# Expert tiles of pads first, rows and results laid out by partition, and folds of w2 moved into the tail of the first attention

## The edit

- The list of tile numbers in the constants is reversed, so that tiles of spare pads come first in the table. A new small table NW says for each of the first three tiles what the semaphore "whole" must have reached before it is loaded: a tile of pads needs what is there from the start of the stage, a real one what GpSimd adds after all scatters and stored pads have landed. The spare rows get a semaphore of their own.
- A partition of XG now takes two rows that lie side by side in DRAM, where it took two rows 128 apart. A token's place in the result is numbered by partition, so that a partition of O reads one contiguous stretch for each part.
- Fold 5 moves behind the last centring job of the first attention, and folds 6 and 7 behind the last logits; the last output job "a" moves ahead of a transpose job of the routing. GpSimd does the gate, the roots and the last variance's root ahead of the scatters there.

```diff
--- before.py
+++ after.py
@@ -169,6 +169,8 @@
         VAR = sb("VAR", [P, 2, TPB])
         RR = sb("RR", [P, 2, NT])
         MR = sb("MR", [P, NT])
+        NWF = sb("NWF", [P, DEPTH])
+        NW = sb("NW", [P, DEPTH], I32)
         MEAN = sb("MEAN", [P, NT])
         half32 = sb("half32", [P, 2, TPB])
         RT = sb("RT", [P, 5, TPB, EXPERTS])
@@ -385,7 +387,7 @@
         for at, T in (("statistics after", 27), ("roots", 28), ("normalise", 28), ("fx", 28), ("fa", 29), ("choose", 29), ("fc", 30)):
             A_ROUTE[3, at] = T
         A_ROUTE[4, "statistics after"] = 31
-        FOLDS = {28: (0, 1, 2), 29: (3, 4), 30: (5, 6, 7)}
+        FOLDS = {28: (0, 1, 2), 29: (3, 4)}
         EARLY = GROUP + 1
 
         def a_route(T, at):
@@ -425,7 +427,8 @@
             return jobs
 
         LAST = PARTS - 1
-        DRAIN = [("cen", LAST), ("var", LAST), ("b", LAST), ("fx", 4, 0), ("a", LAST), ("fa", 4, 0), ("fa", 4, 1), ("fc", 4, 0)]
+        DRAIN = [("cen", LAST), ("fold", 5), ("var", LAST), ("b", LAST), ("a", LAST), ("fx", 4, 0), ("fa", 4, 0), ("fa", 4, 1),
+                 ("fold", 6), ("fold", 7), ("fc", 4, 0)]
         A_ORDER = [j for T in range(FIRST_STEP, LAST_STEP) for j in a_jobs(T)] + DRAIN
         A_JOB = {j: at for at, j in enumerate(A_ORDER)}
         BY_SCALAR = ("xt", "k", "q", "v0", "v1", "g", "cen", "rot", "fold", "b2")
@@ -499,13 +502,13 @@
                 for part in range(3):
                     for g in a_route(T, f"scatter{part}"):
                         scatter(e, g, part, 3)
+            a_gate_o(e, LAST)
+            roots(e, 4)
+            a_o_rstd(e, LAST)
             scatter(e, 3, 0, GROUP)
-            roots(e, 4)
-            a_gate_o(e, LAST)
             scatter(e, 3, 1, GROUP)
-            a_o_rstd(e, LAST)
+            roots(e, 5)
             scatter(e, 3, 2, GROUP)
-            roots(e, 5)
             scatter(e, 3, 3, GROUP)
             scatter(e, 4)
 
@@ -540,7 +543,9 @@
                     if j in A_SREAD:
                         a_scalar_read(e, j)
             a_copy_o(e, LAST)
-            a_scalar_read(e, ("cen", LAST))
+            for j in DRAIN:
+                if j in A_SREAD:
+                    a_scalar_read(e, j)
             route_tanh(e, 4)
 
         def a_copy_o(e, n):
@@ -645,8 +650,8 @@
             a_vector_read(e, ("var", LAST))
             a_vector_read(e, ("b", LAST))
             route_normalise(e, 4, 0)
+            a_vector_read(e, ("a", LAST))
             a_vector_read(e, ("fx", 4, 0))
-            a_vector_read(e, ("a", LAST))
             a_read(e, "a", LAST)
             route_statistics(e, 5)
             route_variances(e, 5)
@@ -1097,8 +1102,10 @@
                 def mark(name, total):
                     return Mark(count(name), k * total)
                 self.k = k
-                self.w1, self.pads = mark("w1_loaded", 32), mark("pads_stored", 16 * (EXPERTS + 1))
+                self.w1, self.pads = mark("w1_loaded", 32), mark("pads_stored", 16 * EXPERTS)
                 self.tiles = mark("tile_table_ready", 1)
+                self.spare = mark("spare_pads_stored", 16)
+                self.whole = mark("rows_whole", 1)
 
                 self.ends = mark("ends_ready", 1)
                 self.b2row, self.b2bank, self.b2read = mark("b2_row_loaded", 16), mark("b2_spread", 2), mark("b2_copied", 1)
@@ -1123,20 +1130,18 @@
                 e.dma_start(W1[:, :, 0:DF], I["w1"]).then_inc(self.w1.sem, 16)
                 e.dma_start(W1[:, :, DF:DF + FC], I["b1T"]).then_inc(self.w1.sem, 16)
 
-                e.dma_start(routed[EXPERTS * REGION:EXPERTS * REGION + SPARE, :], I["pads"][EXPERTS * TILE:EXPERTS * TILE + SPARE, :]).then_inc(self.pads.sem, 16)
+                e.dma_start(routed[EXPERTS * REGION:EXPERTS * REGION + SPARE, :], I["pads"][EXPERTS * TILE:EXPERTS * TILE + SPARE, :]).then_inc(self.spare.sem, 16)
                 e.dma_start(w2r[:, :, :], w2f).then_inc(w2_ready, 16)
                 a_read(e, "b2", 0)
                 e.dma_start(b2row[:, :, :], b2r[:, :]).then_inc(self.b2row.sem, 16)
                 self.tiles.wait(e, 1)
-                self.pads.wait(e, 16 * (EXPERTS + 1))
+                self.spare.wait(e, 16)
                 self.w1.wait(e, 32)
-                for n in range(3):
-                    e.wait_ge(r_scattered[n], 16 * r_rows(self.base + self.count, n))
 
                 def load(tile, k):
                     x = e.value_load(EI[0:1, tile], min_val=0, max_val=EXPERTS - 1)
                     row = e.value_load(RI[0:1, tile], min_val=0, max_val=EXPERTS * REGION + SPARE - TILE)
-                    e.dma_start(XG[:, k, :, :], routed[bass.ds(row, TILE), :].rearrange("(a p) c -> p a c", p=P)).then_inc(self.load[k].sem, 16)
+                    e.dma_start(XG[:, k, :, :], routed[bass.ds(row, TILE), :].rearrange("(p a) c -> p a c", p=P)).then_inc(self.load[k].sem, 16)
                     e.dma_start(WT1[:, k, :], W1[:, bass.ds(x, 1), :].rearrange("p a c -> p (a c)")).then_inc(self.load[k].sem, 16)
 
                 def stored(i, k):
@@ -1144,7 +1149,11 @@
                     e.sem_inc(self.back[k].sem, 1)
                 turns = NTILES // DEPTH
                 for k in range(DEPTH):
+                    rows = e.value_load(NW[0:1, k:k + 1], min_val=1, max_val=3)
+                    e.wait_ge(self.whole.sem, rows)
+                    pass_wait(e)
                     load(slice(k, k + 1), k)
+                e.wait_ge(self.whole.sem, self.k + 2)
 
                 def following(i, k):
 
@@ -1175,12 +1184,18 @@
                 for i in range(BATCH):
                     for part, (first, last) in enumerate(result_parts(i)):
                         e.dma_start(O[:, first:last, :, :].rearrange("p t k c -> p t (k c)"),
-                                    placed[2 * P * first:2 * P * last, :].rearrange("(t p k) c -> p t (k c)", p=P, k=2)).then_inc(self.oload[gates_before(i) + part].sem, 16)
+                                    placed[2 * i * SEQ:2 * (i + 1) * SEQ, :].rearrange("(p t k) c -> p t (k c)", p=P, k=2)[:, first - i * TPB:last - i * TPB, :]).then_inc(self.oload[gates_before(i) + part].sem, 16)
 
             def gpsimd(self, e):
+                if self.k == 0:
+                    e.sem_inc(self.whole.sem, 1)
                 e.wait_ge(self.begin, 1)
                 for g in self.routes:
                     scatter(e, g)
+                for n in range(3):
+                    e.wait_ge(r_scattered[n], 16 * r_rows(self.base + self.count, n))
+                self.pads.wait(e, 16 * EXPERTS)
+                e.sem_inc(self.whole.sem, 1)
                 with e.Fori(0, NTILES // DEPTH) as i:
                     for k in range(DEPTH):
                         self.ready.wait(e, i, k)
@@ -1284,6 +1299,8 @@
                 st(e.tensor_tensor(HOT[:, :, :], HOT[:, :, :], START[:, :].unsqueeze(1).to_broadcast([P, NTILES, EXPERTS + 1]), ALU.mult))
                 st(e.tensor_reduce(RJ[:, :], HOT[:, :, :], AX.X, ALU.add))
                 st(e.scalar_tensor_tensor(out=RJ[:, :], in0=number, scalar=float(TILE), in1=RJ[:, :], op0=ALU.mult, op1=ALU.add))
+                st(e.tensor_scalar(NWF[:, :], EJ[:, 0:DEPTH], float(EXPERTS), float(self.k + 1), ALU.is_lt, ALU.add))
+                st(e.tensor_copy(NW[:, :], NWF[:, :]))
                 st(e.tensor_scalar(EJ[:, :], EJ[:, :], float(EXPERTS - 1), None, ALU.min))
                 st(e.tensor_tensor(HOT8[:, :, :], EJ[:, :].unsqueeze(2).to_broadcast([P, NTILES, EXPERTS]),
                                    of(T_NAME, EXPERTS).unsqueeze(1).to_broadcast([P, NTILES, EXPERTS]), ALU.is_equal))
@@ -2268,9 +2285,9 @@
     c["blk"] = (h[:, None] == h[None, :]).astype(np.float32)
     c["inv"] = (1.0 / np.arange(TAYLOR, 0, -1)).astype(np.float32)
     c["thr"] = np.repeat(THETA * 2.0 ** np.arange(SQUARINGS), NROT).astype(np.float32)
-    c["tok"] = 2 * (np.arange(NT)[None, :] * P + np.arange(P)[:, None]).astype(np.float32)
+    c["tok"] = 2 * (np.arange(NT)[None, :] // TPB * SEQ + np.arange(P)[:, None] * TPB + np.arange(NT)[None, :] % TPB).astype(np.float32)
     c["tri"] = (np.arange(P)[:, None] < np.arange(P)[None, :]).astype(np.float32)
-    c["tab"] = np.concatenate([np.arange(EXPERTS + 1) * REGION, np.arange(MAXT) * TILE, np.arange(NTILES), np.arange(EXPERTS + 1)]).astype(np.float32)
+    c["tab"] = np.concatenate([np.arange(EXPERTS + 1) * REGION, np.arange(MAXT) * TILE, np.arange(NTILES)[::-1], np.arange(EXPERTS + 1)]).astype(np.float32)
     pads = np.zeros((EXPERTS * TILE + SPARE, ROW), np.float32)
     pads[:, P:P + EXPERTS] = 2 * NT * P + np.arange(len(pads))[:, None]
     c["pads"] = pads
```

## What the kernel has to compute

```python
x = x + attn_a(layernorm(x))          # chunked linear attention, gated, 16 heads
x = x + ffn(layernorm(x))
x = x + attn_b(layernorm(x))          # softmax attention with ALiBi bias
x = x + ffn(layernorm(x))

def ffn(x, ...):                      # E = 8 experts, K = 2, D = 128, DF = 512
    residual = x
    xn = layernorm(x) * ln_g + ln_b
    abel = gelu(xn @ abel_w + abel_b)
    tw, ti = top_k(xn @ gate_w_moe + gate_b_moe, K)
    tw = softmax(tw)
    wdense = sum(tw[..., None] * onehot(ti), axis=2)
    h = gelu(einsum('bsd,edf->besf', xn, w1) + b1)
    eo = einsum('besf,efd->besd', h, w2) + b2
    moe = einsum('besd,bse->bsd', eo, wdense)
    rot = expm(gens[0]) @ expm(gens[1]) @ expm(gens[2])
    nonabel = moe @ rot
    g = sigmoid(concatenate([abel, nonabel], -1) @ mix_w + mix_b)
    return residual + abel * (1 - g) + nonabel * g
```

## Baseline

| | us or share |
|---|---|
| median of 3 runs | 1364.65 (1364.21 to 1366.47) |
| the profiled execution | 1368.49, its span 1366.6 |
| granted TensorE clock, mean | 0.916 |
| TensorE matmul busy | 1102.0 us, 81% |
| VectorE busy | 786.6 us, 58% |
| ScalarE busy | 761.8 us, 56% |
| GpSimd busy | 398.8 us, 29% |

### Profiler output for the unedited kernel

The page is one execution under the profiler, slowest core; times in us unless marked ns, Lnnn a source line. Parts: engine busy times, 40 slices in busy tenths (PEclk is TensorE's granted clock), DMA queues, the critical chain, the costliest instruction groups (busy, mean ns, idle before and its releaser), DMA issues. The chain is left out here.

```text
span 1366.6 us, 26362 instructions
## 1 busy us (share of the span) xinstructions
PE 1102.0 (81%) x8218; PEld 640.3 (47%) x8219; DVE 786.6 (58%) x2391; ACT 761.8 (56%) x1155; POOL 398.8 (29%) x387
## 2 busy tenths in 40 slices
PE   4898887862888983689999999999999863889880
PEld 2566555551777872222333233323333322778770
DVE  3768778765466546764345545554444534556446
ACT  2232222115454540478999888988899882454540
POOL 3223362754244442011001104110400522344431
PEclk9999898875899996799999999999999985999995
DMA  7010000126333335433300321032100134333336
GB/s 237 2 50 1 10 27 4 63 68 224 113 126 129 112 130 152 65 48 109 108 1 1 114 105 36 1 113 104 36 1 1 36 124 136 118 123 122 118 101 196
DMA packets 79051, 114.99 MB, mean 84 GB/s; under 512 B 14672, under 2 KB 53872, under 8 KB 78000
## 3 DMA queue, kind: packets, MB, share of 16 engines
q1 hardware_dynamic: 65888, 89.26, 20.1%
q0 software_dynamic: 9088, 20.00, 4.3%
q10 hardware_dynamic: 3984, 4.55, 1.7%
HBM read 56.39 MB, written 39.08 MB: 70 GB/s over the span
## 5 line engine op out<-in xcount | busy, mean ns | idle before, releaser
L2061 PE MATMUL pairC<-EX,V9b 128*9 128x512 f32 x2048 | 273.7, 607 | 4.5 <-DVEq L1988 2.0
L1189 POOL DMA_INDIRECT placed<-YG,DTI x156 | 152.4, 977 | 229.4 <-DVE YG L1318 197.6
L1734 ACT ACTIVATE EX<-pairA 128x1024 f32<-128x1024 f32 x171 | 179.0, 1047 | 21.2 <-DVE pairA L1947 14.1
L1734 ACT ACTIVATE EX<-pairJ 128x1024 f32<-128x1024 f32 x171 | 178.9, 1046 | 20.9 <-DVE pairJ L1947 14.6
L1734 ACT ACTIVATE EX<-pairB 128x1024 f32<-128x1024 f32 x170 | 177.9, 1046 | 21.7 <-DVE pairB L1947 17.2
L936 POOL DMA_INDIRECT routed<-XNR,DI x128 | 125.8, 982 | 194.5 <-DVE XNR L1072 159.6
L1422 PE MATMUL pairC<-w2r,HT 128*128 x1248 | 154.7, 277 | 3.9 <-issue 3.1
L1422 PEld LDWEIGHTS pairC<-w2r,HT 128*128 128x128 f32 x1248 | 149.3, 192 | 12.8 <-issue 10.2
L1214 ACT ACTIVATE XGT<-pairJ,lnbT,lngT 128x256 f32<-128x256 f32 x78 | 44.0, 564 | 146.0 <-PE pairJ L1405 146.0
L1255 ACT ACTIVATE HT<-pairA,WT 128x256 f32<-128x256 f32 x208 | 85.3, 471 | 60.8 <-PE pairA L1412 60.5
L1412 PE MATMUL pairA<-XGT,WT 128*128 128x256 f32 x416 | 102.7, 391 | 0.0
(11 more groups left out here) (360 smaller groups left out, 2059.5 us busy)
## 6 DMA issues: line engine op xcount, KB each, us to landing
WT<-W SPq DMA_DIRECT2D x78, 258.0 KB, 2.4
XG<-routed SPq DMA_DIRECT2D x78, 144.0 KB, 2.3
O<-placed SPq DMA_DIRECT2D x6, 1056.0 KB, 10.0
QB<-spreadQ SPq DMA_DIRECT2D x12, 512.0 KB
KAb<-spreadK SPq DMA_DIRECT2D x12, 512.0 KB
spreadQ<-QS SPq DMA_DIRECT2D x9, 512.0 KB, 5.0
spreadK<-QS SPq DMA_DIRECT2D x9, 512.0 KB, 5.1
W<-in_w_dram SPq DMA_DIRECT2D x2, 2048.0 KB, 8.6
```

Of the source, the lines that this page charges most:

```text
L1189: e.indirect_dma_start(out=placed, out_offset=bass.IndirectOffsetOnAxis(ap=DTI[:, k, a:a + 1], axis=0), in_=YG[:, k, a, :], in_offset=None ...
L1734: e.activation(EX[:, N % 6, :], pairs3[N % 3][:, :], ACT.Exp).then_inc(b_exp, 1)
L2061: last = e.matmul(bank[6 + U % 2][PART * r:PART * r + D + 1, :], VB[:, i % 2, g, R * s + r, :], EX[:, (2 * T + r // 2) % 6, 512 * (r % 2): ...
```

## Forecast, written ahead of the run

The prediction took the kernel as latency-bound where the change acts, with TensorE waiting for rows at each expert stage's opening. Openings 13 + tail 8 + row loads 3 + result loads 1 = 25 us, 1364.65 to 1340 us, range 1330 to 1352.

## Timing with the edit

Change in run time: -1.4%.

The changed kernel takes 1349.63 us in the median of 4 runs (1347.07 to 1353.1), the kernel before 1365.56 (1364.21 to 1368.73). The ratio is 0.9862, with a 95% interval of 0.9833 to 0.9891: faster by 16 us between the medians, by 19 us by the ratio.

The account below looks back on a forecast made before the run.

Parts of the forecast that it names:

- The openings: Opening of each expert stage: pad tiles loaded before scatters land, issued 7.5 us sooner; 6.5 us each, 13 in all.
- The tail: End of the first attention: folds moved and GpSimd's work reordered bring table and scatters some 8 us sooner.
- The layout: Expert stages: halved row-load packets, 0.1 us less weight-load wait in 26 turns, 3 us; result loads 1 us.
- crowding: Stage openings: stores of pads and scatters share the DMA engines with the early loads; 1 us allowed.
- the folds at their busy time of 4 us: First attention's tail: fold matmuls ahead of the last chunk; 16 of 24 in step 30 take 2.9 us, all about 4.
- GpSimd's order: First attention's tail: scatters and a product delay the last variance's root, 294.30 to 299.58; moving them brings the table forward.
- The slower case: Later folds hold back W1 and w2, early loads, pads and scatters crowd; both stages open later, about 1370 us; slower 0.03.

## Looking back

### Why the prediction was right in its main cause, and its gain 6 to 9 us too large

The prediction was 1340 us, 25 us under the kernel before, in a range of 1330 to 1352; measured were 1349.63 us and a gain of 16 us between the medians, 19 by the ratio of 0.9862. So the time lies at the upper end of the range. The main cause of the gain is the one that was named first: tiles of pads are loaded before the scatters have landed. With the tile numbers alone put back in their old order the ratio to before was 0.9920 and the openings took 14.75 and 14.22 us from table to first w1 matmul, where the changed kernel took 9.97 and 9.56. That is 9.4 us of the gain. The tail of the first attention gives 5.4 to 6.5 us, the layout 2 to 3. Together that is 17 to 19 us, which fits the 18.3 that the two traces differ by outside of code that the change doesn't touch.

**The openings, forecast 6.5 us each, measured 4.8 and 4.7.** The prediction let the first load leave 7.5 us sooner and took off 1 us for crowding. The step that failed put the first load at the end of the table. The trace of the changed kernel shows that SyncE needs 2.45 us from the start of the table's last cast to the issue (three reads of table entries stand between, each with its checks), and in the kernel before the load had been 8.09 us behind the cast: 5.6 us gained, not 7.5. Then the load met the stores of pads: from issue to first transpose 4.40 us in place of 3.22 (and 2.71 from there to the first w1 matmul in place of 3.17). With the stores held back until after the first load it took 3.39, so the stores are the cause of 1 us of it. The prediction had named the crowding and allowed 1 us for it, which was the right size; what was too high was the 7.5 that it started from. The DMA engines' sharing is also what the Trainium skill has in "DMA: Bandwidth & Descriptors", section "Queues, rings and completion order": an engine takes turns, packet by packet, between the queues that have work for it. By that rule a load beside stores from another queue lands later, and the trace agrees with 4.40 against 3.39 us.

**The tail, forecast 8 us, measured 5.4 to 6.5.** From the last state update to the first tile table the two kernels with the old tail took 49.70 and 50.82 us, the four with the new one 43.79 to 44.90. The step that failed took the folds at their busy time of 4 us. With only the folds put back, the stretch grew by 2.1 to 2.7 us, and with the folds moved and the old order of GpSimd it was 3.5 us under the old tail. The reason is TensorE's clock. Ahead of the last chunk TensorE waits 2.8 to 2.9 us for a state update, and during this wait or up to 1.5 us behind it the granted clock falls from 1.00 (2.4 GHz) to 0.50 (1.2 GHz) in all eight traces. In the kernel before, what came next was the folds: 24 fold matmuls in 4.6 us (282.83 to 287.41), then 1.08 us for the chunk's value matmuls. With the folds moved away the chunk takes their place: 1.94 us for the same value matmuls and 2.08 for the output product that took 1.16. So 1.8 us of the gain went back to the slow clock, which stayed with what was left. In the three other profiled kernels with the new tail the same two groups took 3.5 to 3.8 us together, so the loss was 1.3 to 1.8 us. The granted clock shows it in the answer for two stretches of the changed kernel (us; busy time and instructions of TensorE, its weight loads, VectorE, ScalarE and GpSimd; granted clock; DMA share; GB/s).

```profile
280.00:293.00 13.00, 10.10 (x103) 8.47 (x103) 10.22 (x42) 1.27 (x3) 2.42 (x3) 0.74 0.05 18
293.00:303.00 10.00, 5.99 (x48) 5.26 (x46) 8.15 (x38) 1.56 (x4) 7.81 (x7) 1.00 0.14 49
```

The same two stretches of the kernel before:

```profile
280.00:293.00 13.00, 8.90 (x79) 7.78 (x79) 8.14 (x31) 3.48 (x6) 2.12 (x3) 0.87 0.16 61
293.00:303.00 10.00, 6.67 (x31) 6.15 (x31) 6.48 (x23) 0.00 (x0) 8.76 (x8) 0.52 0.12 38
```

The mean clock around the chunk is 0.74 against 0.87. How long it stayed low there differed between executions, 6.8 us in this one and 3.4 in the kernel before, but also 3.4 us in two others with the new tail; the chunk met it in all of them. Behind the chunk the mean clock is 1.00 against 0.52, but there TensorE is busy for 6 us of 10 and most of the chain is VectorE's and GpSimd's, so the fast clock buys less than the slow one costs. The Trainium skill ("TensorE: Matmul & The Clock Gate", section "Part 1: The HAM clock gate (the "warmup" mystery)") says that the low clock is the default and that activity releases it; the trace agrees, as the value matmuls behind a wait of 2.9 us take 1.94 us and behind busy folds 1.08.

**GpSimd's order** went as forecast, which was that taking the scatters and a product from ahead of the last variance's root brings the table forward: the root starts 1.6 us behind the variance, no longer 5.4, and the order alone is worth 3.1 to 3.8 us, where the forecast leaves some 4 for it. That the two changes add up was tested (47.02 and 47.36 us with one of them, 50.82 with neither, 44.3 in the mean with both). A term of 0.4 us a stage was left out of the forecast: the two new operations of VectorE that say which of the first tiles may be loaded early stand ahead of the table.

**The layout, forecast 3 us from the row loads and 1 from the result loads, measured 2 to 3 and nothing.** The size of the 3 nearly came out, the mechanism did not, so that is in part luck. The weight load behind the row load was said to land 0.1 us sooner; its median went from 2.4 to 2.5 us, and with the old layout put back it is 2.5 too. What got shorter is the issue of the row load on SyncE's queue, from 0.38 to 0.34 us, which fits a turn of three tiles that is 0.1 us shorter; that one makes the other is argued, not tested. With the old layout alone put back, eleven turns in the middle took 146.4 us in each stage, against 145.3 and 145.5 in the mean with the new one, 2 us for both. In stage 1 the first and last tiles add up to 1 us more: 169.37 us from first to last w1 matmul against 166.87 to 167.63. Between the two traces that stretch shrank by 1.5 and 2.1 us, but the second stage of the kernel before was slow by 2 us that the old layout alone doesn't bring back, and the changed kernel lost time at its last tile. The 0.4 us between the last weighted tile and the first result used is not the layout: four kernels with the new layout took 9.31 to 9.45 us there, the one with the old layout 9.36.

**The slower case**, in which late folds hold back W1 and w2, did not come: the load of W1 left only at 307.00, behind the store of the last fold, although the stage could begin at 302.35, but it had landed at 317.8, well ahead of the table at 330.35, and both openings took nearly the same time from table to first w1 matmul (9.97 and 9.56 us). The row of b2, queued behind these loads, did make TensorE wait 5.07 us in stage 1; its product was there before VectorE wanted it.

### What to carry to other kernels

Work that depends on nothing (here tiles of pads) can fill a pipeline while the last writes land; price it by what the load's own issue and landing still cost after the new release, not by the whole wait that falls away. Look at who else holds the queue of the engine that must read the first result: the same stores that slowed the load by 1 us kept TensorE waiting for 7.46 us when they stood between the first transpose and its reader. And work moved off a stretch in which TensorE's clock is low is worth less than its busy time, since the low clock then falls on what comes next: here 4.6 us of matmuls moved away gave 2.1 to 3.5.

### What the runs showed of the hardware that was not expected

In the second stage the last tile had a slow spell in three of the seven profiled kernels with the changed code or parts of it (one execution of each). TensorE waits there for the last tile's load; where the wait was 2.2 to 2.3 us the granted clock fell to the lower level for 3.4 us, and w1 matmuls that take 1.9 us took 3.55:

```profile
1305.19 0.44 PE L1422 MATMUL pairJ<-ident,XG 128*128 128x128 f32 x2 [2.21 <-DMA WT<-W]
1305.47 3.55 PE L1429 MATMUL pairB<-XGT,WT 128*128 128x256 f32 x8
```

The windows of that time in the changed kernel:

```profile
1300.00:1306.00 6.00, 3.50 (x19) 2.67 (x19) 2.43 (x9) 2.44 (x6) 3.84 (x4) 0.96 0.40 124
1306.00:1309.00 3.00, 3.00 (x10) 2.37 (x9) 0.71 (x4) 1.16 (x3) 0.00 (x0) 0.51 0.07 23
```

The time from the last tile's transpose to the last w1 matmul was 7.0 us in these three and 5.3 in the other five, the kernel before among them. From first to last w1 matmul these three took 170.58, 170.81 and 170.87 us, while the two kernels whose wait was 0.76 and 1.18 us took 167.56 and 167.31. (With the stores of pads held back the wait was 0.97 and the stretch 169.15, but there the low clock of the opening lasted 6 us into it.) A wait of 2.04 us (the kernel before) and one of 2.66 us (with the old layout) passed without a fall of the clock, so the length of the wait alone does not decide it. Why the last load comes late in some executions was not tried.
